# Two-modality cross-attention on eight cores: x of batch 0 loaded and transposed later, the first modality's value products in three passes

## The chip, the cores and the metric

The kernel runs on all 8 cores of one Trainium2 chip. Each core takes two of the sixteen batches and a full copy of the weights; the cores exchange nothing. The metric is the device time in microseconds of the slowest core, as the median of a few runs.

## The reference

For each batch a text of 256 rows (`x`, 512 wide) attends to two contexts of 256 rows, 256 wide: modality 0 (`ctx_512`) and modality 1 (`fside_BxSxS_0`). Cut to what matters:

```
x1n = layernorm(x);  x2n = layernorm(context)
q = x1n @ Wq + bq;   k = x2n @ Wk + bk;   v = x2n @ Wv + bv
attn = softmax(q k^T / sqrt(512));        out_m = (attn @ v) @ Wo + bo
y    = out_0 + out_1 + x
out  = layernorm(y) @ fc_W + fc_b + y
```

## The kernel before

Each engine has a program of its own, written out by hand as a list of calls at the end of its block, and the engines meet only through semaphores. An engine does its list strictly in order, so a call that waits holds up all that stands behind it. The sections of the work are these.

Weights are joined first: `joined_weights(m, e)` on TensorE (L289) multiplies chunk `e` of the query and key weights of modality `m` (the tile `qk`, loaded in four chunks by `load_qk`, L227) into four PSUM banks, `M`. `output_weights(i)` (L387) joins the value weights and the output weights (`vo`) in the same way, into `WA`; `WA_ORDER = (0, 2, 1, 3)` makes calls 0 and 2 those of modality 0 and calls 1 and 3 those of modality 1.

A product in "three passes" has both operands split into a high part (`fp32r`, copied by ScalarE, names with `hi_`) and a low remainder (`lo_`, by VectorE or GpSimd), and is summed as high·high + high·low + low·high. Products in plain f32 need no split. `SPLIT_VO` (L209) lists the value chunks that are split: before, those of modality 1. `hi_vo` (L547, ScalarE) and `lo_vo` (L1031, GpSimd) make the two parts.

The text goes: `load_x(b)`, moments and normalising on VectorE (`x_moments`, `norm_x`) with the root on GpSimd (`rstd_x`), eight transposes on TensorE (`turn_z1(b)`, L312), four copies `hi_z1` on ScalarE and four remainders `lo_z1` on VectorE; then `project_batch` and `project` multiply by `M` after `hi_M` and `lo_M` have split it. The contexts go through `ctx_moments`, `rstd_ctx`, `norm_ctx(m)` (L781, four VectorE instructions, in place) and `turn_z2(k)` (L362), which waits for all four of them. `bias_product`, `query_product` (ScalarE), `sum_bias_products` and `sum_products` (GpSimd, L1036 and L1040) and `key_term` make a bias column; `row_terms` (L343) makes rows that ScalarE copies out before `row_term_columns` (L353) reads them. `output_row(m, e)` (L827, VectorE) sums a constant row, and `lo_vo(m, e)` may only start behind it. Scores, softmax (`row_max`, `exp`, `normalise`), transposed probabilities (`turn_probs`), `context`, `output`, the last layernorm (`turn_y`) and `linear` follow.

In the profile every plain matmul has the line of the helper `mm`, L287, and every ScalarE copy that of `copy`, L545; the tiles tell them apart. The memory of `z2` and of `y` goes by the name `z` in the profile, that of `tT` and the transposed probabilities by `tT`. A plain f32 matmul has two records, an `fp32r` one has one.

Of the kernel before, what the change touches and what calls it, by code (L numbers as in the profile page):

```python
# [32 lines left out]
def build(nc, a):  # L33
# [25 lines left out]
    with ctx:  # L59
# [100 lines left out]
        def vcol(n, m, j):  # L160
            return vec[:, vec_at[n, m] + j:vec_at[n, m] + j + 1]
# [44 lines left out]
        WARM_UP = 11  # L206
        CTX_ORDER = (0, 2, 1, 3)
        WA_ORDER = (0, 2, 1, 3)
        SPLIT_VO = [(1, e) for e in range(EC)]  # L209

        DVE_QK1 = ()

# [13 lines left out]
        def _(sp):  # L226
            def load_qk(m, e):  # L227
                sp.dma_start(qk[m][:, e, :], a[f"qk{m}"][e * P:(e + 1) * P, :]).then_inc(qk_loaded[m][e], 16)  # L228

            def load_x(b):  # L230
                sp.dma_start(x_in[:, b * T:(b + 1) * T, :].rearrange("p t d -> p (t d)"),  # L231
                             x_rows[b]).then_inc(x_loaded[b], 16)
# [24 lines left out]


            load_qk(0, 0)
            load_x(0)  # L260
            load_qk(0, 1)
            load_qk(0, 2)
            load_qk(0, 3)
            load_x(1)
# [20 lines left out]
        def _(pe):  # L285
# [196 lines left out]
            warm_up()  # L482
            joined_weights(0, 0)
            joined_weights(0, 1)
            turn_z1(0)
            joined_weights(0, 2)
            joined_weights(0, 3)
            project_batch(0, 0)
            project_batch(1, 0)
# [9 lines left out]
            joined_weights(1, 3)  # L499
            scores(0)  # L500
            scores(1)
            row_terms()
            project(2)
            turn_z2(2)
            key_term(1)
            turn_z2(3)
            row_term_columns()
            project(3)
            output_weights(0)
            scores(2)  # L510
# [29 lines left out]
        def _(act):  # L540
# [51 lines left out]
            def hi_fc(c):  # L592
                act.wait_ge(fc_loaded, 16)
                act.wait_ge(M_full, 2 * DC)
                copy(fc_hi[:, c, :], fcW[:, c, :], scale=vcol("ln_g", None, c)).then_inc(fc_hi_done, 1)

            def exp(k):
# [61 lines left out]
            hi_M(0, 2)  # L659
            hi_M(0, 3)  # L660
            query_product(0, 0)
            query_product(0, 1)
            bias_product(0, 3)
            query_product(0, 2)
            query_product(0, 3)
            hi_z1(1, 0)
# [2 lines left out]
            hi_z1(1, 3)  # L669
            bias_product(1, 0)  # L670
            bias_product(1, 1)
            evict_t(0)
            evict_t(1)
            bias_product(1, 2)
# [12 lines left out]
            hi_vo(1, 0)  # L687
            hi_vo(1, 1)
            evict_z2(2)
            exp(0)  # L690
            hi_vo(1, 2)
            hi_fc(0)
            evict_z2(3)
            hi_vo(1, 3)
            normalise(0)
            evict_probs(0)
            hi_fc(1)
            hi_WA(0)
            exp(1)
            normalise(1)  # L700
            exp(2)
            hi_WA(1)
            exp(3)
            hi_WA(2)
            normalise(2)
            hi_fc(2)
            evict_probs(1)
            hi_fc(3)
            evict_probs(2)
            hi_WA(3)  # L710
            normalise(3)
            hi_row(0)
            hi_row(1)
            evict_probs(3)
            hi_c(0)
            hi_c(1)
            hi_c(2)
            constant_row(0)
            hi_c(3)
            centre_y(0)  # L720
            constant_row(1)
            hi_y(0)
            centre_y(1)
            centre_y(2)
            hi_y(1)
# [6 lines left out]
        def _(dve):  # L732
# [207 lines left out]
            output_row(1, 1)  # L940
            evict_t(2)
            row_terms()
            output_row(1, 2)
            exp_biases(0)
            exp_biases(1)
            output_row(1, 3)
            invert(0)
            evict_t(3)
            lo_WA(0)
            invert(1)  # L950
            row_max(2)
            exp_biases(2)
            linear_row(0)
            shift_row(0)
            row_max(3)
            exp_biases(3)
            lo_fc(0)
            lo_WA(1)
            invert(2)
            lo_WA(2)  # L960
            linear_row(1)
            linear_row(2)
            linear_row(3)
            shift_row(1)
            lo_WA(3)
            invert(3)
            shift_row(2)
            shift_row(3)
            lo_fc(1)
            lo_c(0)  # L970
            lo_c(1)
            lo_c(2)
            residual(0)
            y_moments(0)
            lo_fc(2)
            lo_c(3)
            residual(1)
            y_moments(1)
            residual(2)
            lo_y(0)  # L980
            y_moments(2)
            lo_fc(3)
            lo_y(1)
            residual(3)
            y_moments(3)
            lo_y(2)
            lo_y(3)
            result(0)
            result(1)
            result(2)  # L990
            result(3)
# [3 lines left out]
        def _(pool):  # L995
# [81 lines left out]
            lo_row(0)  # L1077
            lo_row(1)
            residual_row(0)
            residual_row(1)  # L1080
            add_linear_row(0)
            residual_row(2)
            residual_row(3)
            rstd_y(0)
            rstd_y(1)
            rstd_y(2)
            add_linear_row(1)
            add_linear_row(2)
            add_linear_row(3)
            rstd_y(3)  # L1090


# [29 lines left out]
```

## Time and profile before

| | |
|---|---|
| median of 3 runs | 98.39 us (98.37 to 98.56) |
| the profiled execution, its own time | 98.98 us |
| its span on the slowest core (core 7) | 97.2 us; the other cores 96.2 to 96.9 us |
| busy: PE, PEld, DVE, ACT, POOL | 91.1, 74.8, 56.6, 45.2, 37.7 us |
| chain that ended last | PE 86%, DMA 8%, all others 1% or less each |
| granted TensorE clock (PEclk) | 9, that is 90% or more of full speed, in all 40 slices |
| DMA | 10.62 MB, most of it in the first third of the span |

PE is TensorE's matmuls, PEld its weight loads, DVE VectorE, ACT ScalarE, POOL GpSimd. The chain follows the last instruction back through what released each step. Times inside a profile count from the start of the span; the execution's own time is 1.8 us more than its span.

### The profile page before, as it was taken

The page shows a single profiled execution, that of the slowest core. Times are in us where ns is not written, and L with a number is a line of the kernel's source. Part 1 is how long each engine was busy: PE and PEld are TensorE (multiplying, and loading weights), DVE is VectorE, ACT ScalarE, POOL GpSimd, SP SyncE. Part 2 cuts the span into 40 slices and gives each one's busy share as a digit, 9 for nine tenths or more (in the row PEclk, how much of TensorE's full clock was granted, in tenths as well). Part 3 has the DMA queues.
Part 4 walks back from the last instruction along what each step waited for, and adds up shares of the span by engine and source line. Part 5 has one row for each costly group of instructions (what it writes and reads, how often), then busy time and mean ns, then how long its engine had stood idle before and what let it go on. Part 6 is the DMA issues. An engine that isn't in the chain of part 4 may idle for free.

```text
span 97.2 us, 1392 instructions; the slowest of 8 cores (96.2 to 97.2 us)
## 1 busy us (share of the span) xinstructions
PE 91.1 (94%) x460; PEld 74.8 (77%) x460; DVE 56.6 (58%) x128; ACT 45.2 (46%) x96; POOL 37.7 (39%) x48
## 2 busy tenths in 40 slices
PE   5992999998999999999999999999999999999980
PEld 5990888987989857885588747888878788888870
DVE  1006466983879799296004985993619637832930
ACT  5200449504368925609829948949512244142000
POOL 6000200299540465702990000007290499982000
PEclk9999999999999999999999999999999999999999
DMA  2998999999999700000000000000000000000272
GB/s 63 244 227 286 271 312 317 319 327 341 308 297 300 282 19 0 7 0 0 0 0 0 0 0 0 0 0 0 0 7 0 0 0 3 0 0 0 105 262 71
DMA packets 4477, 10.62 MB, mean 109 GB/s; under 512 B 499, under 2 KB 755, under 8 KB 4470
## 3 DMA queue, kind: packets, MB, share of 16 engines
q1 hardware_dynamic: 4326, 10.51, 34.7%
q8 instruction: 4, 0.07, 0.3%
q10 hardware_dynamic: 144, 0.02, 0.1%
q14 instruction: 3, 0.02, 0.1%
HBM read 9.48 MB, written 1.05 MB: 108 GB/s over the span
## 4 chain that ended last, share of the span: by engine, by line
PE 86%; DMA 8%; DVE 1%; SPq 1%; issue 0%; ACT 0%
PE prod L287 40%; PE turn L287 39%; DMA qk<-in_qk_dram 8%; PE turn L317 1%; PE turn L461 1%; PE prod L370 1%; PE prod L422 1%; PE turn L422 1%; PE prod L461 1%; PE turn L370 1%; DVE z L891 0%; DVE z1T L734 0%; SPq L231 0%; ACT z1T L545 0%; SPq L228 0%
## 5 line engine op out<-in xcount | busy, mean ns | idle before, releaser
L287 PE MATMUL prod<-qk 128*128 128x258 f32 x64 | 15.2, 385 | 1.8 <-DMA qk<-in_qk_dram 1.8
L287 PEld LDWEIGHTS prod<-qk 128*128 128x128 f32 x64 | 11.9, 194 | 3.6 <-DMA qk<-in_qk_dram 2.2
L287 PE MATMUL turn<-z1T,M 128*128 128x256 f32 (+1 forms) x72 | 12.4, 326 | 0.4 <-DVE z1T L734 0.4
L287 PEld LDWEIGHTS turn<-z1T,M 128*128 128x128 f32 x72 | 10.4, 188 | 1.9 <-issue 0.6
L997 POOL TENSOR_TENSOR vo_lo<-vo,vo_hi 128x770 fp32r<-128x770 f32 x4 | 7.2, 1823 | 5.8 <-ACT vo_hi L545 5.8
L1000 POOL TENSOR_TENSOR u_prod<-u_prod 128x514 f32<-128x514 f32 x6 | 7.0, 1161 | 6.0 <-ACT u_prod L545 5.7
L545 ACT ACTIVATE u_prod<-qk 128x257 f32<-128x257 f32 x8 | 4.0, 511 | 8.0 <-DMA qk<-in_qk_dram 7.2
L997 POOL TENSOR_TENSOR row_parts<-c_row,row_parts 128x512 fp32r<-128x512 f32 x1 | 1.3, 1269 | 15.3 <-ACT row_parts L545 15.3
L287 PE MATMUL turn<-vo 128*128 128x512 f32 x16 | 7.2, 592 | 0.0
L734 DVE TENSOR_TENSOR z1T<-turn,z1T 128x256 fp32r<-128x256 f32 (+1 forms) x10 | 4.3, 472 | 4.3 <-ACT z1T L545 4.3
L1061 POOL TENSOR_TENSOR z<-z,f_row 128x512 f32<-128x512 f32 x4 | 5.1, 1292 | 3.9 <-ACT f_row L545 3.6
L762 DVE BATCH_NORM_STATS2 x_bn<-x_in 128x6 f32<-128x512 f32 x4 | 2.6, 682 | 6.6 <-DMA x_in<-in_x_dram 6.6
L1016 POOL TENSOR_TENSOR x_ve<-x_mv,eps 128x2 f32<-128x2 f32 x2 | 0.4, 193 | 15.2 <-DVE x_mv L765 15.2
L737 DVE SCALAR_TENSOR_TENSOR WA<-turn,vec,WA 128x512 fp32r<-128x512 f32 x2 | 1.5, 752 | 8.0 <-ACT WA L545 8.0
L545 ACT ACTIVATE z1T<-turn 128x256 fp32r<-128x256 f32 (+1 forms) x10 | 3.6, 432 | 5.2 <-PE turn L317 5.2
L834 DVE SCALAR_TENSOR_TENSOR c_row<-vo,c_row 128x512 f32<-128x512 f32 x8 | 6.0, 750 | 0.1
L287 PE MATMUL turn<-ones 128*128 128x128 f32 x22 | 5.1, 428 | 1.1 <-DVE ones L895 1.1
L545 ACT ACTIVATE z2T<-z,y_mv 128x512 f32<-128x512 f32 x4 | 2.9, 722 | 6.8 <-DVE y_mv L880 6.8
L287 PE MATMUL prod<-WA,z1T 128*128 128x512 f32 x24 | 6.0, 397 | 0.0
L287 PE MATMUL turn<-WA,z1T 128*128 128x512 f32 x24 | 5.9, 395 | 0.0
L1056 POOL TENSOR_TENSOR x_in<-x_in,c_row 128x512 f32<-128x512 f32 x4 | 5.1, 1290 | 1.7 <-ACT c_row L545 1.7
L287 PE MATMUL prod<-fc_hi,M 128*128 128x256 f32 (+1 forms) x24 | 5.7, 319 | 0.0
(129 smaller groups left out, 204.5 us busy)
## 6 DMA issues: line engine op xcount, KB each, us to landing
qk<-in_qk_dram SPq DMA_DIRECT2D x8, 385.0 KB, 10.5
vo<-in_vo_dram SPq DMA_DIRECT2D x4, 770.0 KB, 16.8
x_in<-in_x_dram SPq DMA_DIRECT2D x2, 512.0 KB, 8.7
fcW<-in_L_xattn_fc_W_dram SPq DMA_DIRECT2D x1, 1024.0 KB, 19.0
out_dram<-z SPq DMA_DIRECT2D x3, 256.0 KB, 3.0
z<-in_ctx_dram SPq DMA_DIRECT2D x1, 512.0 KB, 11.9
z<-in_fside_BxSxS_dram SPq DMA_DIRECT2D x1, 512.0 KB, 14.5
out_dram<-z SPq DMA_DIRECT2D x2, 128.0 KB, 1.9
```

Of the source, the lines that this page charges most:

```text
L287: return nc.tensor.matmul(out, l, r, start=start, stop=stop)
L370: last = nc.tensor.transpose(z2T_banks[k][:, n * P:(n + 1) * P], z2[:, m, n, j * P:(j + 1) * P], ident[:])
L422: last = nc.tensor.transpose(s_banks[k][:, kt * S + t * P:kt * S + (t + 1) * P], probs[:, k, t, kt * P:(kt + 1) * P], ident[:])
L461: last = nc.tensor.transpose(y_banks[n][:, c * P:(c + 1) * P], yn[:, n, c * P:(c + 1) * P], ident[:])
L545: return nc.scalar.activation(out, in_, ACT.Identity if "bias" in kw else ACT.Copy, **kw)
L734: return nc.vector.tensor_tensor(out, in_, h.bitcast(F32), ALU.subtract)
L762: nc.vector.bn_stats(x_bn[:, n, :], x_in[:, n, :]).then_inc(x_bn_done, 1)
L834: nc.vector.scalar_tensor_tensor(c_row[:], vo[m][:, e, KW:], vo[m][:, e, BV:BV + 1], c_row[:], ALU.mult, ALU.add).then_inc(c_parts, 1)
L997: return nc.gpsimd.tensor_tensor(out, in_, h.bitcast(F32), ALU.subtract)
L1000: return nc.gpsimd.tensor_tensor(out, a, b, ALU.add)
L1056: nc.gpsimd.tensor_tensor(x_in[:, n, :], x_in[:, n, :], c_row[:], ALU.add).then_inc(res_ready, 1)
L1061: nc.gpsimd.tensor_tensor(y[:, n, :], y[:, n, :], f_row[:], ALU.add).then_inc(yf_ready, 1)
```

## The change

The load of x for batch 0 moves one place back in the queue, behind the second chunk of `qk`. Its transposes move behind the third chunk's products. The four value chunks of modality 0 are now split too, so that all four `output_weights` calls run in three passes, with four more `hi_vo` on ScalarE and four more `lo_vo` on GpSimd. The order lists of all engines are rearranged around this. In the diff, cut to what is spoken of below, the pieces are in the order of SyncE, TensorE, ScalarE, VectorE, GpSimd.

```diff
-        SPLIT_VO = [(1, e) for e in range(EC)]
+        SPLIT_VO = [(m, e) for m in (0, 1) for e in range(EC)]
...
             load_qk(0, 0)
+            load_qk(0, 1)
             load_x(0)
-            load_qk(0, 1)
             load_qk(0, 2)
...
             joined_weights(0, 1)
+            joined_weights(0, 2)
             turn_z1(0)
-            joined_weights(0, 2)
             joined_weights(0, 3)
...
             scores(1)
-            row_terms()
             project(2)
             turn_z2(2)
+            turn_z2(3)
+            row_terms()
             key_term(1)
-            turn_z2(3)
             row_term_columns()
             project(3)
             output_weights(0)
             scores(2)
+            scores(3)
             turn_probs(0)
-            scores(3)
             output_weights(1)
+            output_weights(2)
             turn_probs(1)
-            output_weights(2)
+            context(0)
+            turn_probs(2)
             output_weights(3)
-            turn_probs(2)
-            context(0)
             context(2)
...
             turn_y(1)
+            linear(0)
             turn_y(2)
-            linear(0)
+            turn_y(3)
             linear(1)
-            turn_y(3)
...
             def hi_vo(m, e):
                 act.wait_ge(vo_loaded[m][e // 2], 16)
                 act.wait_ge(M_full, 2 * DC)
+                act.wait_ge(bias_products, 2 * EC)
...
-            bias_product(0, 2)
             hi_z1(0, 0)
             hi_z1(0, 1)
+            bias_product(0, 2)
             hi_z1(0, 2)
...
             evict_t(0)
+            bias_product(1, 3)
             evict_t(1)
...
             hi_M(1, 0)
+            hi_vo(0, 3)
             hi_M(1, 1)
-            bias_product(1, 3)
-            query_product(1, 0)
             hi_M(1, 2)
             hi_M(1, 3)
+            query_product(1, 0)
             query_product(1, 1)
+            hi_vo(0, 0)
             query_product(1, 2)
+            hi_vo(0, 2)
             query_product(1, 3)
+            evict_z2(2)
             row_terms()
+            hi_vo(0, 1)
+            hi_vo(1, 2)
             hi_vo(1, 0)
...
+            norm_ctx(0)
             ctx_moments(1)
             key_term(0)
-            norm_ctx(0)
             output_row(0, 0)
...
             row_max(0)
             norm_ctx(1)
-            row_max(1)
+            output_row(1, 1)
             key_term(1)
...
             sum_products(0)
+            sum_bias_products(1)
             rstd_ctx(1)
-            sum_bias_products(1)
+            lo_vo(0, 3)
+            lo_vo(0, 0)
             sum_products(1)
+            lo_vo(0, 2)
+            lo_vo(0, 1)
             lo_vo(1, 0)
```

How the order moves is shown at three places. On SyncE, at the start of its list, each row is a load (`qk` a chunk of weights, `x_in` the text of one batch):

```order
 L225 UNCONDITIONAL_BRANCH
-L228 DMA qk<-in_qk_dram 128x770
+L228 DMA qk<-in_qk_dram 128x770 x2
 L231 DMA x_in<-in_x_dram 128x1024
-L228 DMA qk<-in_qk_dram 128x770 x3
+L228 DMA qk<-in_qk_dram 128x770 x2
 L231 DMA x_in<-in_x_dram 128x1024
```

The text of batch 0 is the third transfer now and was the second; the third chunk of weights stays the fourth.

On TensorE, between the scores of modality 0 (`turn<-z2T,tT`) and the first value product, before: `prod<-z1T,M 4x512` is `row_terms`, the two groups of twelve are `project(2)` and `project(3)`, L370 is `turn_z2`, L359 `row_term_columns`.

```order
L287 MATMUL turn<-z2T,tT 128x256 x8
L287 MATMUL prod<-z1T,M 4x512 x8
L287 MATMUL turn<-z1T,M 128x512 x12
L370 MATMUL prod<-ident,z 128x128 x4
L287 MATMUL prod<-ones,u_part 128x1 x2
L370 MATMUL prod<-ident,z 128x128 x4
L359 MATMUL prod<-ident,probs 128x4 x4
```

And now:

```order
L287 MATMUL turn<-z2T,tT 128x256 x8
L287 MATMUL turn<-z1T,M 128x512 x12
L370 MATMUL prod<-ident,z 128x128 x8
L287 MATMUL prod<-z1T,M 4x512 x8
L287 MATMUL prod<-ones,u_part 128x1 x2
L359 MATMUL prod<-ident,probs 128x4 x4
```

`row_terms` went from the front of `project(2)` to behind both transposes of modality 1.

On GpSimd, around the sums for the bias column of modality 1, before (`ctx_ve` and `ctx_rstd` are `rstd_ctx(1)`; `u_prod` and `u_part` the sums, `sum_bias_products(1)` the first of the three and `sum_products(1)` the rest; `vo_lo` is `lo_vo`):

```order
L1016 TENSOR_TENSOR ctx_ve<-ctx_mv,eps 128x4
L1018 TENSOR_TENSOR ctx_rstd<-ctx_ve,minus_half 128x4
L1000 TENSOR_TENSOR u_prod<-u_prod 128x514 x3
L1000 TENSOR_TENSOR u_part<-u_prod 128x257
L997 TENSOR_TENSOR vo_lo<-vo,vo_hi 128x770 x4
```

And now, with the line numbers of the changed file:

```order
L1006 TENSOR_TENSOR u_prod<-u_prod 128x514
L1022 TENSOR_TENSOR ctx_ve<-ctx_mv,eps 128x4
L1024 TENSOR_TENSOR ctx_rstd<-ctx_ve,minus_half 128x4
L1003 TENSOR_TENSOR vo_lo<-vo,vo_hi 128x770 x2
L1006 TENSOR_TENSOR u_prod<-u_prod 128x514 x2
L1006 TENSOR_TENSOR u_part<-u_prod 128x257
L1003 TENSOR_TENSOR vo_lo<-vo,vo_hi 128x770 x6
```

Two of the new remainders stand ahead of `sum_products(1)`, two behind it, and then the four old ones.

## Rows read from the trace of the kernel before

**Rows 1.** The chain in order of time: start us, us, what.

```profile
11.72 0.87 PE turn L317 x8
12.60 3.48 PE prod L287 x16
...
31.81 3.45 PE turn L287 x16
35.26 1.86 PE prod L287 x8
...
39.90 0.44 PE prod L370 x4
...
55.28 3.44 PE turn L287 x8
58.72 2.78 PE prod L287 x12
```

**Rows 2.** Timeline of PE at the start: start us, us, instruction, [idle before it].

```profile
1.05 5.07 PE L287 MATMUL turn<-ones 128*128 128x128 f32 x22 [1.05 <-DVE ones L895]
...
9.71 2.01 PE L287 MATMUL prod<-qk 128*128 128x258 f32 x8 [1.80 <-DMA qk<-in_qk_dram]
```

**Rows 3.** Timelines of DVE and ACT at the start.

```profile
7.84 1.28 DVE L762 BATCH_NORM_STATS2 x_bn<-x_in 128x6 f32<-128x512 f32 x2 [6.57 <-DMA x_in<-in_x_dram]
...
10.52 1.00 DVE L770 TENSOR_SCALAR z<-x_in,x_mv,x_rstd 128x512 f32<-128x512 f32 x2 [1.18 <-POOL x_rstd L1018]
...
10.71 0.51 ACT L545 ACTIVATE u_prod<-qk 128x257 f32<-128x257 f32 x1 [0.51 <-DMA qk<-in_qk_dram]
11.98 1.21 ACT L545 ACTIVATE z1T<-turn 128x256 fp32r<-128x256 f32 x4 [0.76 <-PE turn L317]
14.81 1.78 ACT L545 ACTIVATE M<-prod,g1s 128x258 fp32r<-128x258 f32 x4 [1.62 <-PE prod L287]
```

**Rows 4.** Timelines of DVE and POOL around both calls of `norm_ctx`, in narrow windows.

```profile
27.46 1.38 DVE L784 TENSOR_SCALAR z<-z,ctx_mv,ctx_rstd 128x256 f32<-128x256 f32 x4
...
34.67 1.09 POOL L1000 TENSOR_TENSOR u_prod<-u_prod 128x514 f32<-128x514 f32 x1 [1.25 <-ACT u_prod L545]
35.22 0.69 DVE L784 TENSOR_SCALAR z<-z,ctx_mv,ctx_rstd 128x256 f32<-128x256 f32 x1
...
35.91 1.30 POOL L1000 TENSOR_TENSOR u_prod<-u_prod 128x514 f32<-128x514 f32 x1
35.83 1.52 DVE L784 TENSOR_SCALAR z<-z,ctx_mv,ctx_rstd 128x256 f32<-128x256 f32 x1
...
37.29 0.64 POOL L1000 TENSOR_TENSOR u_part<-u_prod 128x257 f32<-128x257 f32 x1
...
38.00 0.40 DVE L784 TENSOR_SCALAR z<-z,ctx_mv,ctx_rstd 128x256 f32<-128x256 f32 x1
```

**Rows 5.** Timelines of POOL and DVE near the end.

```profile
80.60 0.56 POOL L1018 TENSOR_TENSOR y_rstd<-y_ve,minus_half 128x1 f32<-128x1 f32 x1
...
81.40 1.00 POOL L1018 TENSOR_TENSOR y_rstd<-y_ve,minus_half 128x1 f32<-128x1 f32 x1
...
81.24 0.73 DVE L737 SCALAR_TENSOR_TENSOR fc_lo<-fcW,vec,fc_hi 128x512 fp32r<-128x512 f32 x1
```

**Rows 6.** Timelines of ACT and DVE ahead of the second `norm_ctx`.

```profile
32.66 0.83 ACT L545 ACTIVATE M<-prod,g1s 128x258 fp32r<-128x258 f32 x2
33.38 1.22 ACT L545 ACTIVATE u_prod<-prod,vec 128x257 f32<-128x257 f32 x3
...
33.96 0.74 DVE L834 SCALAR_TENSOR_TENSOR c_row<-vo,c_row 128x512 f32<-128x512 f32 x1
```

**Rows 7.** The tile `vo`: durations in ns, least, median and greatest, first and last start.

```profile
L545 ACT ACTIVATE vo_hi<-vo x4: 832/840/848, 38.0 to 46.6; 128x770 fp32r<-128x770 f32 x4
L997 POOL TENSOR_TENSOR vo_lo<-vo,vo_hi x4: 1810/1818/1846, 39.0 to 49.1; 128x770 fp32r<-128x770 f32 x4
```

**Rows 8.** Timeline of ACT at the copy behind `row_terms`.

```profile
37.16 0.59 ACT L545 ACTIVATE probs<-prod 4x512 f32<-4x512 f32 x1 [2.57 <-PE prod L287]
```

More of the change, by code:

```diff
@@ L594, in hi_fc @@
                 act.wait_ge(M_full, 2 * DC)
+                act.wait_ge(bias_products, 2 * EC)
                 copy(fc_hi[:, c, :], fcW[:, c, :], scale=vcol("ln_g", None, c)).then_inc(fc_hi_done, 1)
@@ L661, in _ @@
             query_product(0, 0)
+            bias_product(0, 3)
             query_product(0, 1)
-            bias_product(0, 3)
             query_product(0, 2)
@@ L671, in _ @@
             bias_product(1, 1)
+            bias_product(1, 2)
             evict_t(0)
+            bias_product(1, 3)
             evict_t(1)
-            bias_product(1, 2)
             evict_z2(0)
@@ L677, in _ @@
             hi_M(1, 0)
+            hi_vo(0, 3)
             hi_M(1, 1)
-            bias_product(1, 3)
-            query_product(1, 0)
             hi_M(1, 2)
             hi_M(1, 3)
+            query_product(1, 0)
             query_product(1, 1)
+            hi_vo(0, 0)
             query_product(1, 2)
+            hi_vo(0, 2)
             query_product(1, 3)
+            evict_z2(2)
             row_terms()
+            hi_vo(0, 1)
+            hi_vo(1, 2)
             hi_vo(1, 0)
+            hi_fc(0)
             hi_vo(1, 1)
-            evict_z2(2)
+            hi_vo(1, 3)
+            evict_z2(3)
             exp(0)
[L691 to L694, printed above, removed]
+            hi_WA(0)
             normalise(0)
-            evict_probs(0)
[L697 to L703, printed above, removed]
+            exp(1)
+            hi_fc(1)
+            normalise(1)
+            hi_WA(1)
+            exp(2)
+            evict_probs(0)
             hi_WA(2)
             normalise(2)
-            hi_fc(2)
             evict_probs(1)
-            hi_fc(3)
+            exp(3)
             evict_probs(2)
+            normalise(3)
+            hi_c(0)
             hi_WA(3)
-            normalise(3)
+            hi_c(1)
+            evict_probs(3)
             hi_row(0)
[L713 to L716, printed above, removed]
             hi_c(2)
@@ L719, in _ @@
             hi_c(3)
+            hi_row(1)
             centre_y(0)
             constant_row(1)
+            hi_fc(2)
             hi_y(0)
+            hi_fc(3)
             centre_y(1)
@@ L937, in _ @@
             norm_ctx(1)
-            row_max(1)
+            output_row(1, 1)
             key_term(1)
-            output_row(1, 1)
             evict_t(2)
             row_terms()
+            evict_t(3)
+            row_max(1)
+            exp_biases(0)
             output_row(1, 2)
-            exp_biases(0)
             exp_biases(1)
+            invert(0)
+            row_max(2)
             output_row(1, 3)
-            invert(0)
-            evict_t(3)
             lo_WA(0)
+            row_max(3)
             invert(1)
-            row_max(2)
+            shift_row(0)
+            linear_row(0)
             exp_biases(2)
-            linear_row(0)
-            shift_row(0)
-            row_max(3)
+            lo_fc(0)
             exp_biases(3)
-            lo_fc(0)
             lo_WA(1)
+            linear_row(1)
             invert(2)
+            lo_fc(1)
+            invert(3)
             lo_WA(2)
-            linear_row(1)
+            shift_row(1)
             linear_row(2)
+            shift_row(2)
             linear_row(3)
-            shift_row(1)
             lo_WA(3)
-            invert(3)
-            shift_row(2)
+            lo_c(0)
             shift_row(3)
-            lo_fc(1)
-            lo_c(0)
             lo_c(1)
@@ L973, in _ @@
             residual(0)
+            lo_c(3)
             y_moments(0)
+            residual(1)
             lo_fc(2)
-            lo_c(3)
-            residual(1)
+            residual(2)
             y_moments(1)
-            residual(2)
             lo_y(0)
+            lo_fc(3)
+            residual(3)
             y_moments(2)
-            lo_fc(3)
+            y_moments(3)
             lo_y(1)
-            residual(3)
-            y_moments(3)
             lo_y(2)
+            result(0)
             lo_y(3)
-            result(0)
             result(1)
@@ L1077, in _ @@
             lo_row(0)
+            residual_row(0)
             lo_row(1)
-            residual_row(0)
             residual_row(1)
-            add_linear_row(0)
+            rstd_y(0)
             residual_row(2)
             residual_row(3)
-            rstd_y(0)
+            add_linear_row(0)
+            add_linear_row(1)
+            add_linear_row(2)
             rstd_y(1)
             rstd_y(2)
-            add_linear_row(1)
-            add_linear_row(2)
+            rstd_y(3)
             add_linear_row(3)
-            rstd_y(3)
 def kernel(**inputs):
```

## The prediction

> **What bounds the kernel now.** I read the chain of waits in order of time first. The reader is to see that it goes from one TensorE piece to the next [rows 1]: from 16 us to the end of the matmuls, but for a short wait behind the second transposes of the text, TensorE is late for nothing but itself, so whatever it does less is won, and whatever it must wait for anew is lost. Then its timeline at the start: eleven warm-up products, and one wait of 1.80 us for the second chunk of weights, until 9.71 [rows 2]. The timelines of VectorE and ScalarE show what the transposes need: x lands at 7.84, both normalised tiles are there at 11.52 [rows 3]. Last the two calls of `norm_ctx`. The first takes 1.38 us for four instructions with GpSimd at rest. The second takes 3.18 us, 35.22 to 38.40, and its instructions end one by one about 0.15 us behind GpSimd's: 35.91 after 35.76, 37.35 after 37.21; the last, free again, takes 0.40 [rows 4]. While GpSimd has an instruction in work, such a normalisation stands still. The reverse shows near the end: a root on GpSimd takes 1.00 us instead of 0.56 where a VectorE instruction with two inputs from SBUF (`lo_fc`) began 0.16 us ahead of it [rows 5].
>
> The Trainium skill, "SBUF — State Buffer", section "Who interferes with whom", says the same as a rule: VectorE in a two-port mode, or with two SBUF inputs, and a reading GpSimd hold a shared port in turn, and the second blocks until the first is done. By that rule the new GpSimd instructions speak against this change; these rows agree.
>
> All times below are on core 7's clock in the profiled execution (span 97.2, own time 98.98). The median of the runs is 98.39, 0.59 lower; I add the sum to the median.
>
> **The value products.** A call of `output_weights` in plain f32 takes 3.44 us, one in three passes 2.78 [rows 1]. Two calls change: 2 × 0.66 = **1.32 us less**, on the chain. The four new copies (0.84 us each) and four new remainders (1.82 each) [rows 7] lie beside TensorE. The first modality's remainders are needed behind `project(3)`, which by the middle part below ends after 47; four times 1.82 from 33.7 with the sums of 3.3 us between them are done by 45, or 47 if the last copy is late: no wait there, with little to spare.
>
> **The start.** The second chunk is now needed at 7.91 (9.71 less 1.80). As second transfer it should land no later than x did there, 7.84, being smaller; so that wait goes. x is third, behind the same bytes that the second chunk was behind, so I take 9.69 for its landing. Its chain of 3.68 us (7.84 to 11.52) puts the transposes at 13.37. The third chunk, landed at 10.71 [rows 3], is multiplied ahead of them until 12.45: TensorE waits 0.9 there, and 1.1 ahead of that chunk. Transposes (0.88) to 14.25, the fourth chunk (1.74) to 15.99; before it ended at 16.08 [rows 1]. But ScalarE had both chunks' time for its four copies `hi_z1` and idled 1.62 us before `hi_M` [rows 3]; now it has one chunk's. Copies begin 0.26 behind the transposes' start, 13.63, take 1.21 with a bias product of 0.4 in their midst: `hi_M` begins at 15.24, not 14.81, and the products behind it at about 16.3 instead of 16.08. **0.2 us more.** Bounds: a landing of x 1 us sooner gives a gain of 0.5 or so, then held by the third chunk; 0.5 us later loses 0.7.
>
> **The middle.** `row_terms` (1.86 us) stood ahead of `project(2)` and now stands behind both transposes of modality 1. Before, those began at 39.90, 1.50 us after `norm_ctx(1)` was done [rows 1, 4]. Now TensorE asks for them at 39.90 − 1.86 + 0.2 = 38.24.
>
> What does `norm_ctx(1)` meet? ScalarE's new `hi_vo(0, 3)` waits for the end of the last weight product, 31.81 + 0.2; with 0.8 for it and three `hi_M` of 0.42 the last of these ends at 34.05, where it was 33.49 [rows 1, 6]. VectorE's `output_row(1, 0)` came 0.47 later and the normalisation 1.26 behind that: 34.5 and 35.8. GpSimd has `lo_vo(0, 3)` in work, from 32.9 at the earliest, and from 33.7 if the `output_row` calls hold up the root and the sum ahead of it; `output_row(1, 0)` has two SBUF inputs and waits for its end, at 34.7 to 35.5, and the normalisation begins at 35.9 to 36.7. By then `lo_vo(0, 0)` runs: its high part is copied behind two query products of 0.4, done at 35.6, so it holds 35.7 or 36.1 to 37.5 or 37.9. Behind it `sum_products(1)`, whose last product is ready at 37.2, follows at once with 3.26 us (34.67 to 37.93 [rows 4]), until 40.8 to 41.2. One normalisation passes after each of these four instructions, the last 0.15 us behind the fourth: 41.0 to 41.4. TensorE, ready at 38.24, waits 2.7 to 3.1; I take **3.0 us more**. No row shows a remainder of 1.82 beside a normalisation, so the bounds are wide: 0.2 us if only the sums block (four instructions of 0.35 fit in before them), 2.0 if one normalisation slips in first, 4.2 if GpSimd is held up by each in turn as well.
>
> Then `row_terms` again: ScalarE's copy of 0.59 [rows 8] had `key_term` and a transpose to hide behind, and now `key_term(1)` alone, 0.44 long; with the handovers **0.2 us more**. `key_term(1)` itself needs the sums, done at 41.2, and is reached at 44. What else is moved earlier on GpSimd's queue is the root of modality 1 behind `sum_bias_products(1)`: needed at 35.8, done by 33.7. On VectorE `norm_ctx(0)` and `ctx_moments(1)` now precede the first `key_term` and make `u_col` some 1 us late; `evict_t` and ScalarE's list behind it have the wait of `hi_vo(0, 3)` as cover.
>
> **The end.** `row_max(1)`, `exp` and `evict_z2(3)` come later, behind five `hi_vo`, but the scores of modality 1 come later too: I find no wait. The tightest is `shift_row(3)`, last in a VectorE list that `invert(3)` holds up, with 0.2 us to spare ahead of `context(3)`. `linear(0)` ahead of `turn_y(2)` saves at most 0.1.
>
> **Sum:** −1.32 + 0.2 + 3.0 + 0.2 − 0.1 = **+2.0 us**: 98.39 + 2.0 = **100.4 us** (100.98 for an execution like the profiled one).
>
> **Rivals.** *The port is not held by the remainders.* If `lo_vo` lets normalisations pass, `norm_ctx(1)` needs 1.38 us from 35.9, is done at 37.3 and TensorE does not wait: −1.32 + 0.2 + 0.2 − 0.1 = −1.0, **97.4**, faster. For it: the trace shows only sums and roots against VectorE. Against it: the remainder is the same GpSimd instruction with two SBUF inputs. It decides as soon as the normalisations end before 38.2.
>
> *Part of it.* The normalisations come ahead of `lo_vo(0, 0)`, or x lands early, and the wait is 0.7 to 1.7: 98.1 to 99.1, about **98.6**.
>
> *The clock falls in the wait.* A wait of 3 us is longer than any here; after 1.80 us the products run on at 2.01 for eight records. The warm-up's 22 records of 128 columns take 4.9 us, 0.22 each, and 258 columns take 0.22 behind it [rows 1, 2]: half the column rate, the lower of the two levels by pace, though the page's clock line shows 9 in that stretch too. Such a stretch again would lose half of 4.9, so 2.4: **102.8**. "TensorE: Matmul & The Clock Gate" of the Trainium skill, section "Why this matters for your kernels", warns of idle gaps between bursts for this reason.
>
> *The split does nothing,* because the three passes wait for their remainders: then 1.32 is not won, **101.7**.
>
> **How the numbers follow.** The lock on the port is shown twice, and both engines' lists hang on the same ScalarE copies, so the order of events is firm: 0.67 for the forecast (its own range 99.4 to 101.6: waits of 2.0 to 4.2 with the start as taken), 0.08 for the clock, 0.03 for the split that does nothing, 0.09 for the part case, 0.13 for the remainders letting pass. What a measurement of this kernel can tell from no change is about 0.2%, 0.2 us. Of the part case 0.02 is faster, 0.05 the same, 0.02 slower; so faster 0.15, same 0.05, slower 0.80. The range 98.4 to 101.9 takes 0.3 us of the start's bound above 101.6 and leaves out the faster rival, some of the part case and most of the clock.
>
> **What would show it.** Right: in the changed profile PE waits once for about 3 us at L370, put down to VectorE's normalisation; those four take over 4 us, each ending behind a GpSimd instruction; `output_weights` takes 2.8 us four times; no wait for the second chunk, but one ahead of the third and one ahead of the transposes. Wrong: normalisations of 0.4 us beside a `lo_vo` of 1.8, no wait at L370, or a new wait at the value products or behind them that I have not priced.

## The result, and the profile after

The changed kernel takes **112.13 us** (median; 98.54 for the kernel before, measured beside it), ratio 1.139, 95% interval 1.134 to 1.143. Forecast was 100.4, range 98.4 to 101.9. It is slower, as forecast, but by 13.6 us in place of 2.0. The profiled execution took 112.22 us, its span on the slowest core (core 5) 110.4.

Of the page of the changed kernel, the busy times, the slices of TensorE's work and of its granted clock, and the chain's shares:

```profile
span 110.4 us, 1434 instructions; the slowest of 8 cores (105.8 to 110.4 us)
...
PE 103.1 (93%) x468; PEld 87.0 (79%) x468; DVE 64.3 (58%) x128; ACT 47.5 (43%) x100; POOL 46.0 (42%) x52
...
PE   6986999999999994999999999999999999999990
...
PEclk9999888888888888888888888888888888888888
...
PE 77%; DMA 8%; DVE 7%; issue 2%; ACT 1%; SPq 1%; ACTq 0%
```

The clock line is the news: 9 in all slices before, 8 from the fifth slice to the end now. TensorE has as many instructions as its three-pass products need, but is busy 103.1 us, 12.0 more than before. The windows on core 5 give the level (us of the stretch, busy us and instructions of PE, PEld, DVE, ACT, POOL, then PEclk, DMA share, GB/s):

```profile
8.00:10.00 2.00, 1.91 (x8) 1.34 (x8) 0.12 (x1) 0.40 (x1) 0.00 (x0) 1.00 1.00 277
10.00:12.00 2.00, 1.03 (x4) 0.91 (x5) 1.38 (x4) 0.00 (x0) 0.39 (x2) 0.82 1.00 290
12.00:40.00 28.00, 27.73 (x142) 24.10 (x141) 20.88 (x53) 15.86 (x37) 13.49 (x14) 0.81 0.77 247
...
44.00:96.00 52.00, 51.73 (x219) 42.75 (x220) 32.43 (x58) 27.26 (x57) 22.12 (x17) 0.81 0.00 1
```

0.81 lies between the levels of 1.00 (2.4 GHz) and 0.50 (1.2 GHz). Cores 0 to 5 fall to it at 10 to 11 us and stay there to the end of the matmuls. Cores 6 and 7 are there earlier (core 6 from 6.9 us, core 7 from 4.7, amid products without a break), go back to 1.00 at about 10.3 (core 6 with a spell at 0.50 behind the wait at L370), and fall for good at about 51.6.

The order of events is otherwise the predicted one. TensorE on core 5, at the start, at the transposes of modality 1, and at the first value product and behind its last:

```profile
7.90 2.01 PE L287 MATMUL prod<-qk 128*128 128x258 f32 x8 [0.46 <-DMA qk<-in_qk_dram]
10.97 2.41 PE L287 MATMUL prod<-qk 128*128 128x258 f32 x8 [1.06 <-DMA qk<-in_qk_dram]
13.25 1.51 PE L317 MATMUL turn<-ident,z 128*128 128x128 f32 x8
...
43.92 1.27 PE L370 MATMUL prod<-ident,z 128*128 128x128 f32 x8 [1.50 <-DVE z L790]
...
47.97 0.42 PE L359 MATMUL prod<-ident,probs 4*128 4x4 f32 x4 [0.27 <-ACT probs L545]
...
51.86 0.43 PE L287 MATMUL turn<-vo_hi 128*128 128x512 f32 x1
...
55.02 4.37 PE L287 MATMUL prod<-z2T,tT 128*128 128x256 f32 x16
```

The wait for the second chunk is 0.46 instead of 1.31 on the same core before (1.80 on core 7 [rows 2]), one of 1.06 stands ahead of the third, and one at L370 as predicted: 1.50 us here, and on core 6, at full clock in that stretch, 2.65:

```profile
40.59 1.60 PE L370 MATMUL prod<-ident,z 128*128 128x128 f32 x8 [2.65 <-DVE z L790]
```

What holds the normalisation is what [rows 4] had shown in small. VectorE's four instructions and GpSimd's beside them, on core 5:

```profile
38.97 4.90 DVE L790 TENSOR_SCALAR z<-z,ctx_mv,ctx_rstd 128x256 f32<-128x256 f32 x4
...
38.64 1.84 POOL L1003 TENSOR_TENSOR vo_lo<-vo,vo_hi 128x770 fp32r<-128x770 f32 x1 [0.74 <-ACT vo_hi L545]
40.43 2.57 POOL L1006 TENSOR_TENSOR u_prod<-u_prod 128x514 f32<-128x514 f32 x2
43.08 0.64 POOL L1006 TENSOR_TENSOR u_part<-u_prod 128x257 f32<-128x257 f32 x1
```

4.90 us where 1.38 do with GpSimd at rest: one passes behind each GpSimd instruction, a remainder `lo_vo` among them.

**Where the time went.** A kernel below (e8) has the same three-pass products at clock 1.00 and TensorE busy 91.5 us. So 103.1 − 91.5 = 11.6 us of the span's 13.2 more (110.4 − 97.2) are the pace of TensorE, 1.6 all else.

Executions of one kernel differ in how many cores fall, and the time is that of the slowest core. The two cores of a pair (0 and 1, 2 and 3, 4 and 5, 6 and 7) fall together, with one exception in all executions, so beside each time below stands how many pairs of all measured executions fell (a mean granted clock under 0.915 on a core of the pair). The ratios leave out executions in which one die strayed from the other; the medians are of all.

### The profile page after: what moved, and what is told of

The parts are those of the page before. It is cut to its first block, busy times and chain, and to the rows that moved or that the text cites. A ratio compares the mean times of both kernels' runs of the same rounds, so it can differ in the third digit from the quotient of the medians.

```text
span 110.4 us, 1434 instructions; the slowest of 8 cores (105.8 to 110.4 us)
## 1 busy us (share of the span) xinstructions
PE 103.1 (93%) x468; PEld 87.0 (79%) x468; DVE 64.3 (58%) x128; ACT 47.5 (43%) x100; POOL 46.0 (42%) x52
## 4 chain that ended last, share of the span: by engine, by line
PE 77%; DMA 8%; DVE 7%; issue 2%; ACT 1%; SPq 1%; ACTq 0%
PE prod L287 39%; PE turn L287 31%; DMA qk<-in_qk_dram 8%; DVE z L790 4%; PE turn L317 1%; PE prod L370 1%; PE turn L461 1%; PE prod L422 1%; PE prod L461 1%; PE turn L370 1%; PE turn L422 1%; DVE M L743 1%; DVE c_row L840 1%; SPq L228 1%; DVE neg_max L816 1%
## 5 line engine op out<-in xcount | busy, mean ns | idle before, releaser
L287 PE MATMUL prod<-qk 128*128 128x258 f32 x64 | 17.7, 429 | 1.5 <-DMA qk<-in_qk_dram 1.5
L1003 POOL TENSOR_TENSOR vo_lo<-vo,vo_hi 128x770 fp32r<-128x770 f32 x8 | 14.6, 1833 | 8.6 <-ACT vo_hi L545 5.5
L287 PEld LDWEIGHTS prod<-qk 128*128 128x128 f32 x64 | 13.1, 214 | 4.3 <-DMA qk<-in_qk_dram 2.3
L287 PE MATMUL turn<-z1T,M 128*128 128x256 f32 (+1 forms) x72 | 14.1, 357 | 0.2 <-DVE z1T L740 0.2
L287 PEld LDWEIGHTS turn<-z1T,M 128*128 128x128 f32 x72 | 11.9, 220 | 1.7 <-issue 0.5
L840 DVE SCALAR_TENSOR_TENSOR c_row<-vo,c_row 128x512 f32<-128x512 f32 x8 | 8.6, 1072 | 0.1
L545 ACT ACTIVATE vo_hi<-vo 128x770 fp32r<-128x770 f32 x8 | 6.5, 842 | 0.9 <-issue 0.9
L790 DVE TENSOR_SCALAR z<-z,ctx_mv,ctx_rstd 128x256 f32<-128x256 f32 x8 | 6.3, 844 | 0.0
L287 PEld LDWEIGHTS turn<-WA,z1T 128*128 128x128 f32 x24 | 5.2, 218 | 1.1
L287 PE MATMUL turn<-fc_hi,M 128*128 128x512 f32 x16 | 6.0, 439 | 0.0
## 6 DMA issues: line engine op xcount, KB each, us to landing
z<-in_ctx_dram SPq DMA_DIRECT2D x1, 512.0 KB, 13.6
```

The costliest lines, as they stand in the source:

```text
L287: return nc.tensor.matmul(out, l, r, start=start, stop=stop)
L545: return nc.scalar.activation(out, in_, ACT.Identity if "bias" in kw else ACT.Copy, **kw)
L790: nc.vector.tensor_scalar(z2[:, m, n, :], z2[:, m, n, :], ctx_mv[:, m, n, 0:1], ctx_rstd[:, m, n:n + 1], ALU.subtract, ALU.mult).then_inc( ...
L840: nc.vector.scalar_tensor_tensor(c_row[:], vo[m][:, e, KW:], vo[m][:, e, BV:BV + 1], c_row[:], ALU.mult, ALU.add).then_inc(c_parts, 1)
L1003: return nc.gpsimd.tensor_tensor(out, in_, h.bitcast(F32), ALU.subtract)
```

## The experiments

| kernel | median us | before, beside it | pairs that fell |
|---|---|---|---|
| before, all four series | 98.52 to 98.73 | | 9 of 224 |
| changed | 112.13 | 98.54 | 44 of 44 |
| e1 new start alone | 112.16 | 98.52 | 14 of 16 |
| e2 changed, old start | 109.19 | 98.52 | 14 of 16 |
| e3 split alone | 110.47 | 98.52 | 15 of 24 |
| e4 changed, no wait at L370 | 111.36 | 98.52 | 16 of 20 |
| e5 new start, filled with ones | 99.05 | 98.73 | 1 of 44 |
| e6 load order alone | 102.77 | 98.73 | 0 of 16 |
| e7 engines' order alone | 99.00 | 98.73 | 2 of 40 |
| e8 e4 with the old start | 101.02 | 98.73 | 0 of 16 |
| e9 new start, pause earlier | 112.88 | 98.71 | 8 of 24 |
| e10 new start, filled with real data | 105.9 | 98.71 | 4 of 24 |
| e11 e2, wait filled | 107.52 | 98.71 | 7 of 24 |
| e12 two chunks split | 98.66 | 98.71 | 0 of 48 |
| e13 the same, held back | 99.26 | 98.64 | 0 of 24 |
| e14 before, with a pause at L370 | 104.22 | 98.64 | 2 of 16 |
| e15 new start, restart on ones | 113.2 | 98.64 | 3 of 16 |
| e16 e4, start filled | 104.13 | 98.64 | 2 of 16 |

The before of one series (e9 to e12) had 7 of its 76 pairs fallen, that of the first two none of 104, so single falls weigh little.

### Which part of the change

The first theory, S, says that the new start lowers the clock. Its rival M says that the denser value products, or the long wait at L370, do. e1 is the kernel before with the new start:

```diff
             load_qk(0, 0)
+            load_qk(0, 1)
             load_x(0)
-            load_qk(0, 1)
...
             joined_weights(0, 1)
+            joined_weights(0, 2)
             turn_z1(0)
-            joined_weights(0, 2)
...
-            bias_product(0, 2)
             hi_z1(0, 0)
             hi_z1(0, 1)
+            bias_product(0, 2)
```

> The kernel before, with only the new start: x of batch 0 third in the load queue, its transposes behind the third chunk, the third bias product amid the copies of the text. Theory S (the start lowers TensorE's clock: in the changed kernel cores 0 to 5 fall to 0.81 at 10.1 to 10.6 us, ahead of everything else that was changed): mean clock near 0.83 and 108 to 112 us. Theory M (the denser value products or the long wait at the transposes of modality 1 lower it): clock 1.00, and by the prediction's term for the start 98.0 to 99.2 us.

The ratio is 1.136 (1.131 to 1.140): a reordering that adds no product gives the whole loss. e2 is the changed kernel with these three pieces undone:

> The changed kernel with the old start put back, all else as changed. Theory S: clock 1.00 again, and time is the prediction's sum without its start term: 98.4 - 1.3 + 3.0 + 0.2 = about 100.2 (99.2 to 101.4), with one wait of 2.5 to 3.5 us at the transposes of modality 1. Theory M: the clock stays near 0.83, 110 to 113 us.

The ratio is 1.107 (1.103 to 1.112), a miss for S: without the new start the clock falls too, only later. On core 0 it goes to 0.50 behind the wait at L370 (2.65 us there) and back; on core 2 it does not; both are at 0.81 from 51 us on. Windows of core 0, then of core 2:

```profile
40.00:42.00 2.00, 2.00 (x9) 1.43 (x8) 1.79 (x1) 0.78 (x1) 1.24 (x1) 0.50 0.04 8
...
44.00:50.00 6.00, 5.66 (x31) 4.71 (x30) 5.26 (x8) 5.55 (x8) 3.66 (x2) 1.00 0.00 0
...
52.00:60.00 8.00, 8.00 (x34) 6.73 (x33) 6.33 (x14) 4.50 (x12) 5.07 (x3) 0.81 0.00 0
...
50.00:51.00 1.00, 1.00 (x7) 0.87 (x6) 0.48 (x4) 1.00 (x5) 0.77 (x1) 1.00 0.00 0
51.00:51.25 0.25, 0.25 (x3) 0.21 (x2) 0.00 (x0) 0.25 (x2) 0.25 (x1) 0.81 0.00 0
```

So both S and M hold, each at its place. e3 is the kernel before with all four chunks split (the new line of `SPLIT_VO` and the new wait in `hi_vo`), the copies behind ScalarE's row terms and the remainders behind the sums:

```diff
             sum_products(1)
+            lo_vo(0, 0)
+            lo_vo(0, 1)
+            lo_vo(0, 2)
+            lo_vo(0, 3)
             lo_vo(1, 0)
```

> The kernel before, with only the value chunks of modality 0 split, their copies and remainders behind the sums for the bias column, so that the normalisation of modality 1 meets no more of GpSimd than before. Theory S: clock 1.00, 97.1 to 98.6 us (1.32 less, and up to 1.5 of wait for the remainders). Theory M with the products as the cause: clock near 0.83 from some point on, 105 us or more; with the long wait as the cause: as theory S.

TensorE waited 5.3 us for ScalarE's copy `evict_z2(3)` of the transposed context, which stood behind `exp(0)`, and that had waited 5.55 us for VectorE's biases while GpSimd made its remainders (9.49 us for five in a row). The clock was 0.50 behind the wait, and on 15 of 24 pairs 0.81 later (from 61 us on cores 2 and 3). M holds for this one too. e4 is the changed kernel with the normalisation freed:

```diff
             scores(1)
+            row_terms()
             project(2)
             turn_z2(2)
             turn_z2(3)
-            row_terms()
...
             lo_vo(0, 3)
+            sum_products(1)
             lo_vo(0, 0)
-            sum_products(1)
```

> The changed kernel, with one remainder less ahead of the sums on GpSimd, and the row terms ahead of project(2) as before, so that the long wait at the transposes of modality 1 goes. Theory S: the clock stays near 0.83, the time falls by the wait alone, 1.3 to 2.5 us at the lower clock: 109.5 to 111 us. Theory M with the wait as the cause: clock 1.00 and 98 to 99 us; with the products as the cause: near 0.83, as theory S.

The ratio is 1.133 (1.128 to 1.139): no wait at L370, and next to nothing won. Its profiled execution shows the clock's price by itself, since cores 4 and 5 kept theirs:

```profile
core 3: 109.2 us, clock 0.829
core 4: 98.7 us, clock 1.000
core 5: 98.8 us, clock 1.000
core 6: 109.5 us, clock 0.830
```

The same program takes 10.5 to 10.8 us more at 0.83 (cores 3 and 6 beside 4).

### The start

R says that the pause ahead of the third chunk, with a common restart behind it, does it; F that all cores run products without a break for too long ahead of it. In e1 the recorded clock falls on core 3 while its TensorE stands still (windows, then the timeline):

```profile
10.00:10.25 0.25, 0.00 (x0) 0.00 (x0) 0.00 (x0) 0.00 (x0) 0.17 (x2) 1.00 0.95 279
10.25:10.50 0.25, 0.00 (x0) 0.00 (x0) 0.00 (x0) 0.00 (x0) 0.25 (x1) 0.82 1.23 217
...
10.54 2.41 PE L287 MATMUL prod<-qk 128*128 128x258 f32 x8 [1.55 <-DMA qk<-in_qk_dram]
```

e5 fills that pause, in e1's TensorE list:

```diff
             joined_weights(0, 1)
+            fill(6)
             joined_weights(0, 2)
...
+            def fill(count):
+                for _ in range(count):
+                    mm(turn[0][:, 0:P], ones[:], ones[:], True, True)
```

> The kernel before with the new start alone (as in e1), and six further 128x128 warm-up products between the second and the third chunk's products of modality 0, so that TensorE has no pause there. Theory R (the pause of 0.3 to 1.2 us ahead of the third chunk and the common restart behind it bring the clock down): the granted clock stays at 1.00, about 99 us. Theory F (what brings it down is that every core's TensorE runs without a pause from the warm-up at 1.05 us through the second chunk's products at 9.5 us, where the kernel before has a pause of 0.8 to 1.8 us at 7.5 to 9 us on six of eight cores): 0.81 from about 10.5 us on, as e1, about 112 us.

These are R's numbers: ratio 1.001 (0.997 to 1.005), no fall in ten of eleven executions. F is out: in the profiled execution TensorE's work is unbroken from the warm-up through the second chunk's products on six of the eight cores, on core 5 through the third's too, and the clock holds (timeline, then a window):

```profile
9.63 1.50 PE L287 MATMUL turn<-ones 128*128 128x128 f32 x12
10.97 1.91 PE L287 MATMUL prod<-qk 128*128 128x258 f32 x8
...
16.00:96.00 80.00, 77.65 (x398) 62.86 (x396) 51.10 (x114) 39.67 (x85) 35.09 (x36) 1.00 0.25 85
```

Six added products, 1.5 us of TensorE's time, are worth 13 us. They do not close every pause: 0.38 and 0.57 us are left behind them on cores 6 and 7, longer than some in e1 (0.23 on core 7, 0.29 on core 4), and the clock of this pair held. So a pair's own pause does not decide alone. e6 has the first piece of e1's diff only, e7 the other two only:

> The kernel before with only the order of the loads changed (x of batch 0 behind the second chunk); TensorE still transposes z1 ahead of the third chunk's products. Theory F: the products of both first chunks run back to back to about 9.5 us on all cores, so 0.81 from about 10.5 us on and about 112 us. Theory R (products of the third chunk restarting together right behind a pause): the pause is there, but transposes restart it; 1.00 throughout if the products have to restart, about 99 us.

> The kernel before with only TensorE's order and ScalarE's changed (the transposes of z1 behind the third chunk's products, that chunk's bias product behind two evictions); the loads in the order of before. The pause of TensorE at 7.5 to 9 us ahead of the second chunk remains. Theory F: no fall, granted clock 1.00, 98.4 to 99.4 us. Theory R: a pause and a common restart with products follow ahead of the third chunk if that lands late; 0.81 from about 10 us, about 112 us.

For e6 the ratio is 1.039 (1.034 to 1.044), and no pair stays at 0.81. Its pause is longer (1.57 to 3.60 us, 3.21 on core 5, for the transposes) and costs time and on six cores a spell at 0.50, but TensorE restarts on transposes. For e7 it is 1.001 (0.998 to 1.004). It has a pause and a restart on products, as R wanted, though ahead of the second chunk: one chunk's products stand ahead of the pause and not two; only 2 of 40 pairs fell, so R alone is not enough. e9 asked for that by making e1's pause come behind the first chunk:

```diff
+            pe.wait_ge(qk_loaded[0][2], 16)
             joined_weights(0, 1)
```

> The kernel before with the new start (as e1), but TensorE holds the second chunk's products until the third chunk has landed too, so that its pause comes 1.9 us after the first products (about 7.7 to 10 us) in place of 3.7 us after them. The restart is again at about 10 to 11 us on all cores, with twice the products behind it. Theory R (a common restart with products behind a pause, at that place, is enough): 0.81 from about 10.5 us on most cores, about 113 us. Theory P (the pause has to come behind some 3.7 us of products on every core): clock 1.00, about 100 us.

The result lies between the two, 8 of 24 pairs. The pause is also longer than e1's, 1.99 to 3.51 us, and on core 0 the clock falls only behind 14 us, 4 us after the restart. e10 fills as e5 does, with four products of `qk`'s first chunk in place of ones; e15 puts e5's `fill(6)` behind the wait, so that the pause stays and TensorE comes out of it on ones:

```diff
             joined_weights(0, 1)
+            pe.wait_ge(qk_loaded[0][2], 16)
+            fill(6)
             joined_weights(0, 2)
```

> As e5, but the pause ahead of the third chunk is filled with four products of the first chunk's own data (128x257, 0.24 us each) in place of products of ones. If it is the pause itself that brings the clock down: 1.00, about 99 us as e5. If e5 escaped because its filler products of ones load TensorE less than real data: 0.81 from about 10.5 us, about 112 us.

> As e5, but the six 128x128 products of ones stand behind the wait for the third chunk, not in it: the pause of 0.3 to 1.3 us stays, and TensorE comes out of it with products of ones. If the step from standing still into products of real data lowers the clock: 1.00 on nearly all pairs of cores, 100.5 us. If the pause itself does it (in e1 the record falls while several cores still stand still): 0.81 from about 10.5 us, 113 us.

4 of 24 and 3 of 16 pairs, where e1 had 14 of 16 (undisturbed by a fall e10 takes 99.3 us, e15 99.96). That real data in the filler take back some of its use is hinted at, not shown: the before of that series has 7 of 76. A soft restart has most of its use although the pause is there. Of what was tried at the start, one conjunction brings nearly every pair down: both chunks' products back to back, a pause, and products of real data right behind it. Each taken away leaves 0 to a third of the pairs, but e6 and e9 lengthen the pause as well, so they change two things at once. Whether the pause has to come on all cores, no run tested.

### The middle

e8 is e4 with the old start:

> The changed kernel with the old start put back (as e2), and with the normalisation of modality 1 freed: on GpSimd the sums of modality 1 go ahead of two value remainders, and the row terms' product goes ahead of project(2) on TensorE. If the fall at 51 us in e2 came from the pause of 2.6 us ahead of the transposes of modality 1 and the restart behind it on all cores: TensorE's wait there at most 0.5 us, granted clock 1.00 to the end, and 97 to 98 us, faster than the kernel before by the 1.3 us of the value products less the rest. If it came from the denser value products alone (three passes at one column per cycle in place of one fp32 pass): 0.81 from about 50 us still, about 107 to 109 us.

The mean clock is 0.98 or more on every core, with all value products in three passes. But the ratio is 1.023 (1.017 to 1.029), a miss by 3 us: the freed wait came back in three others (TensorE, core 7; the first is ahead of the row terms):

```profile
37.28 2.02 PE L287 MATMUL prod<-z1T,M 128*4 128x512 f32 x8 [1.44 <-ACT u_prod L545]
...
43.84 0.41 PE L359 MATMUL prod<-ident,probs 4*128 4x4 f32 x4 [0.56 <-ACT probs L545]
...
56.90 0.47 PE L287 MATMUL prod<-vo_hi 128*128 128x512 f32 x1 [0.69 <-POOL vo_lo L1003]
```

ScalarE's early `hi_vo` copies stand between its query products, and the last of GpSimd's eight remainders ends at 56.75. e11 is e2 with eleven products of ones in the wait:

```diff
+                if k == 2:
+                    pe.wait_ge(query_products, DC + 1)
+                    for _ in range(11):
+                        mm(z2T_banks[2][:, 0:P], ones[:], ones[:], True, True)
                 pe.wait_ge(z2_ready, TILES * (m + 1))
```

> The changed kernel with the old start (as e2), and eleven 128x128 products of ones ahead of the transposes of modality 1, so that TensorE does not stand still for its 2.6 us wait there. If the standstill brought the 0.50 at 38 to 43 us and the 0.81 from 51 us on in e2: neither is there, clock 1.00, 99 to 100.5 us (the wait's time is not won back). If the value products in three passes bring the 0.81 by themselves: from 51 us on as in e2, 107 to 109 us.

The 0.50 is gone, and two thirds of the falls: 7 of 24 pairs in place of 14 of 16, from 49 us on. e14 is the kernel before with eight more reductions on VectorE ahead of `norm_ctx(1)`, so with the pause and without the new value products:

```diff
+                for i in range(8 if k == 0 else 0):
+                    nc.vector.tensor_reduce(scratch[:, i, :], s_banks[k][:].rearrange("p (t s) -> p t s", t=T), AX_X, ALU.max,
+                                            negate=True)
```

> The kernel before with nothing but eight more reductions (0.68 us each, into a scratch tile) on VectorE ahead of the normalisation of modality 1, so that TensorE pauses some 2 to 2.5 us ahead of the transposes of modality 1, as in e2, with the value products of before (modality 0 in one pass). If the pause with the common restart behind it lowers the clock: 0.50 in the pause, and 0.81 from about 50 us on most cores, 106 to 109 us. If it took the denser value products too: clock 1.00 but for the 0.50, 101 to 102.5 us.

The clock does what the second case said, though it is dearer: the ratio is 1.056 (1.052 to 1.059). Core 0, its pause, the spell behind it and the rest:

```profile
41.03 0.66 PE L371 MATMUL prod<-ident,z 128*128 128x128 f32 x4 [2.08 <-DVE z L785]
...
42.00:46.00 4.00, 4.00 (x17) 3.33 (x17) 3.83 (x13) 1.35 (x5) 0.00 (x0) 0.57 0.01 4
46.00:50.00 4.00, 4.00 (x10) 2.64 (x9) 0.98 (x3) 3.72 (x8) 3.01 (x2) 0.58 0.00 0
...
60.00:98.00 38.00, 38.00 (x183) 30.64 (x182) 23.86 (x43) 16.54 (x32) 15.89 (x18) 1.00 0.03 12
```

A pause of 2.08 us costs more in the spell at 0.50 behind it than in itself, but 14 of 16 pairs keep a mean of 0.96 or more. So here too the two together bring most pairs down, a pause of 2.65 us and the denser value products (e2), and less of either brings far fewer: the products with a pause of 1.4 to 1.7 us (e8), with the pause filled (e11), or the pause of 2.08 us with the products of before (e14). e16 is e4 with e5's `fill(6)`, so the changed kernel with the start filled and no wait at L370; the shorter one ahead of the row terms stays (1.65 us on core 0):

> The changed kernel with the pause at the start filled (as e5) and the one at the transposes of modality 1 taken out (as e4). If all of the changed kernel's loss is the clock, and the pauses bring it down: clock 1.00 on nearly all pairs, 100 to 101 us (cores 4 and 5 of e4 had spans of 98.7 at full clock). If the denser value products lower the clock by themselves: 0.81 from about 50 us on most pairs, 107 to 109 us.

Two executions without a fall took 100.8 and 101.36; in the other two one pair fell (107). So of the loss of 13.6 us 2.2 to 2.7 are left where the clock holds and the wait at L370 is gone; the three waits of e8 are there again (1.65, 0.56 and 0.70 us on core 0).

### The part worth having

e12 takes two chunks of modality 0 only, in the lists of before; e13 holds their remainders behind the normalisation:

```diff
+        SPLIT_VO = [(0, e) for e in (2, 3)] + [(1, e) for e in range(EC)]
...
             query_product(1, 3)
+            hi_vo(0, 2)
+            hi_vo(0, 3)
             row_terms()
...
             sum_products(1)
+            lo_vo(0, 2)
+            lo_vo(0, 3)
             lo_vo(1, 0)
```

> The kernel before with its old start, and two of modality 0's four value chunks in three passes (chunks 2 and 3; their rounded copies on ScalarE ahead of the row terms' copy, their remainders on GpSimd behind the sums). It saves 2 x 2 x (4 x 0.43 - 6 x 0.23) / 4 us, about 0.66 us, of value products, if nothing waits for the remainders and the clock stays at 1.00: 97.9 us, ratio 0.993. If GpSimd's remainders hold back VectorE's r_sb as far as the exponentials: as before, 98.5 us. If the denser products lower the clock: over 105 us.

> As e12, but GpSimd's two remainders of modality 0 wait until the normalisation of modality 1 is done, so that they do not hold it back (it took 4.64 us on one core in e12, and TensorE then waited). Theory: the 0.66 us of value products come out as a gain, 97.9 us, ratio 0.993, clock 1.00. Rival: the remainders, now at 38.5 to 42.5 us, hold back r_sb and the exponentials as far as the turned probabilities: 98.5 us.

The ratios are 1.001 (0.999 to 1.003) for e12 and 1.006 (1.005 to 1.008) for e13, the rival's side and beyond. In e13 VectorE's two small `r_sb` sums, which the exponentials need, took 1.02 us for 0.36 before, `exp` came later, and `evict_z2(3)` behind it in ScalarE's list made TensorE wait (core 0):

```profile
43.60 1.02 DVE L808 TENSOR_SCALAR r_sb<-r_sum,r 128x4 f32<-128x4 f32 x2
...
48.76 1.96 PE L287 MATMUL prod<-z2T,tT 128*128 128x256 f32 x8 [0.89 <-ACT z2T L545]
```

No version ran faster than the kernel before: in e13 0.66 us less of products costs two GpSimd instructions of 1.82 us, and VectorE and, through it, ScalarE's list pay for them. In e12 TensorE shows no wait that was not there before (cores 0 to 7 of the profiled execution); where its 0.66 us went stays open.

## Why the prediction was wrong, point by point

- **Value products,** 2.78 us a call: 2.81 at full clock (46.88 to 49.69 on core 2 of e2), 3.16 at 0.81 (51.86 to 55.02). The first modality's remainders held nothing up, as forecast. But the second modality's now queue behind the four new ones, and where the clock was full TensorE waited 0.67 to 0.70 us for the last of them (e4, e8, e11, e16); the sum has no term for that. In the changed kernel, at 0.81 there, no such wait shows.
- **The start,** +0.2: where the clock held, e5 measured +0.3 with the filler, and the four cores of e1 that kept it have spans of 96.0 to 97.1 us, as before (95.8 to 97.1): not to be told from none. The wait ahead of the third chunk was 1.06 for 1.1. The one ahead of the transposes, 0.9 forecast, is absent on core 5, though x landed there at 9.88, not sooner than the 9.69 taken: the third chunk's products, at 0.81, kept TensorE until 13.25 in place of 12.45. On core 7, at full clock there, x landed at 8.40, and no wait shows either.
- **The wait at L370,** 3.0: 2.65 at full clock, 1.50 where TensorE itself came later at 0.81. Mechanism and order as forecast; the first rival (the port not held by the remainders) is out.
- **The copy of the row terms,** +0.2: 0.27 and 0.34 us.
- **The step that failed** is the sum's frame: I added differences to the median as if the products that the change leaves alone kept their pace. The clock stood in one rival only, as a spell at half rate behind the wait at L370, with 0.08 and a price of 2.4. That spell exists (e2, core 0), but a lower level that stays had no place and no price: it measured 11.6 us. I had looked for pauses by their length; the new ones at the start (0.2 to 1.6 us) are no longer than the 1.80 of before, which left the clock at 1.00 [rows 2].
- **At full clock** the sum was too low as well. The three cores of e2 that kept the clock took 99.0 to 100.0 us, about 3.2 more than the 96.5 of before in the mean; the forecast's terms without the start give 1.8. The wait of 0.67 us for the last remainder, on the cores of e11 at full clock, would be part of the 1.4 between them; the rest is not assigned.
- **What stays open** is what the chip weighs for a pair. Three conditions at the start and two in the middle bring most pairs down together; why some pairs escape, and why in e1 the recorded clock falls in the pause itself, no run tells. Nor is a pause always needed: cores 6 and 7 of the changed kernel were at 0.81 ahead of any pause, for 3 and 6 us. A rule by the pause's length alone does not fit: e6's 3.21 us brought no 0.81, e1's 0.29 us on core 4 did.

## What to carry to other kernels

Where all cores run the same TensorE program and the profile shows the full clock throughout, that clock is a resource that an order can lose: price a rival in which it falls for the rest of the kernel (here 13%), above all where a change puts a pause between stretches of dense products that all cores run. Read the granted clock of every core before any other row of the changed kernel; a reordering at the start that looked worth 0.2 us lost 13.6% by itself (e1). Filling such a pause with products of ones is a cheap test of it; here it was a cure at the start, and only in part one in the middle (7 of 24 pairs still fell).

## What the runs showed of the hardware that was not expected

What was not expected is a granted clock of 0.81 that, once there, stayed to the end of the matmuls in nearly every core, and came pair by pair: cores 4 and 5 of e4 at 1.00 beside 6 and 7 at 0.83. The Trainium skill, "TensorE: Matmul & The Clock Gate", section "Seeing it yourself", tells of a limiter of the peak current that takes a die to 13/16 of 2.4 GHz once a third core on it runs dense products. The level agrees: 0.81. The extent does not: here pairs fell, not dies, and the kernel before runs dense products on all eight cores with 215 of 224 pairs at full clock.

Small VectorE instructions are held up by GpSimd's remainders as the normalisation is: in e8 the two of `r_sb` took 3.43 us for 0.36 before, in a stretch of four remainders in a row.
